# Fetching the rows of each tile's last two tokens by plain copies from SP, beside gathers over 126 partitions

### Which function is being tuned?

```python
scores, idx = top_k(sim, 16)                       # for each of two halves of the key
index = idx0[..., :, None] + idx1[..., None, :] * 128
final_scores, pk_idx = top_k(score, 16)            # of the 16 x 16 sums
final_scores = softmax(final_scores)
ind = indices + head * 128 * 128
k = einsum('bnhk,bnhkd->bnhd', kv_scores, keys_table[ind])
v = einsum('bnhk,bnhkd->bnhd', kv_scores, values_table[ind])
sim = causal(einsum('bihd,bjhd->bhij', q, k))
out = einsum('bhij,bjhd->bhid', softmax(sim), v)   # then the output projection, added to x
```

### Which lines change?

GpSimd's gathers cover partitions 0 to 125. The rows for partitions 126 and 127 are fetched by SP: for each unit and each of the two partitions it loads the 16 indices from `row_index` into registers and issues 16 plain copies of one table row each, at the address in the register. The copies of each partition and head have a semaphore of their own. TensorE and VectorE wait for both of these besides the gathers. SP's loop now goes over two tiles, with the load of x and the store of the result placed between the fetches of the units.

```diff
+BY_ROW = 2
+BY_INDEX = P - BY_ROW
...
+            def fetch_late_rows(s, h):
+
+                sp.wait_ge(index_ready, s + 1)
+                sp.sem_inc(sp_gate, 1)
+                sp.wait_ge(combined, s + 1)
+                sp.sem_inc(sp_gate, 1)
+                for i in range(BY_ROW):
+                    p = BY_INDEX + i
+                    _, picked_rows = nc.values_load_multi_w_load_instructions(
+                        row_index[p:p + 1, h, :], engines=[mybir.EngineType.SP], min_val=0,
+                        max_val=HEADS * NUM_KV - 1,
+                        skip_runtime_bounds_check_because="an index is h * NUM_KV plus two positions below NUM_KEYS")
+                    for k in range(TOPK):
+                        sp.dma_start(rows[p:p + 1, h % RING, k, :], table[bass.ds(picked_rows[k], 1), :]
+                                     ).then_inc(late_rows_in[i][h], 16)
...
+            for h in range(HEADS):
+                fetch_late_rows(h, h)
+            load_x_in(0, 1)
+            with sp.Fori(0, (BATCH * TILES - 2) // 2) as t2:
+                for i in range(2):
+                    t = t2 * 2 + 1 + i
+                    for h in range(HEADS):
+                        fetch_late_rows(t * HEADS + h, h)
+                        if h == HEADS - 3:
+                            store_result(t - 1, i)
+                        if h == HEADS - 2:
+                            result_landed(t - 1)
+                    load_x_in(t, i)
...
                     for k in range(TOPK):
                         pool.indirect_dma_start(
-                            out=rows[:, h % RING, k, :], out_offset=None, in_=table,
-                            in_offset=bass.IndirectOffsetOnAxis(ap=row_index[:, h, k:k + 1], axis=0)
+                            out=rows[0:BY_INDEX, h % RING, k, :], out_offset=None, in_=table,
+                            in_offset=bass.IndirectOffsetOnAxis(ap=row_index[0:BY_INDEX, h, k:k + 1], axis=0)
                         ).then_inc(rows_in[h], 16)
...
                         pe.wait_ge(rows_in[h], (b * TILES + ti + 1) * (16 * TOPK))
+                        for i in range(BY_ROW):
+                            pe.wait_ge(late_rows_in[i][h], (b * TILES + ti + 1) * (16 * TOPK))
...
                         dve.wait_ge(rows_in[h], (b * TILES + ti + 1) * (16 * TOPK))
+                        for i in range(BY_ROW):
+                            dve.wait_ge(late_rows_in[i][h], (b * TILES + ti + 1) * (16 * TOPK))
```

More of the change, by code:

```diff
@@ L202, in build @@
         rows_in = [sem(f"rows_in{h}") for h in range(HEADS)]
+        late_rows_in = [[sem(f"late_rows_in{i}_{h}") for h in range(HEADS)] for i in range(BY_ROW)]
         combined, kv_ready, kq_mm, kq_ready = sem("combined"), sem("kv_ready"), sem("kq_mm"), sem("kq_ready")
@@ L211, in build @@
         dve_own = sem("dve_own")
-        dve_gate, pool_gate = sem("dve_gate"), sem("pool_gate")
+        dve_gate, pool_gate, sp_gate = sem("dve_gate"), sem("pool_gate"), sem("sp_gate")
         block = ctx.enter_context(nc.Block())
@@ new lines, in store_result, with result_landed, load_x_in @@
+            def store_result(t, half):
+                sp.wait_ge(result_ready, t + 2)
+                sp.dma_start(out_tiles[bass.ds(t, 1)].rearrange("a p d -> p (a d)"), result[:, half, :]
+                             ).then_inc(out_stored, 16)
+            def result_landed(t):
+                sp.wait_ge(out_stored, t * 16 + 16)
+                sp.sem_inc(result_stored, 1)
+            def load_x_in(t, j):
+                sp.wait_ge(x1_stats, t + 2)
+                sp.dma_start(x_in[:, j, :], x_tiles[bass.ds(t + 3, 1)].rearrange("a p d -> p (a d)")
+                             ).then_inc(x_in_ready[j], 16)
@@ L251, in _ @@
+            t = BATCH * TILES - 1
+            for h in range(HEADS):
+                fetch_late_rows(t * HEADS + h, h)
+                if h == HEADS - 3:
+                    store_result(t - 1, 0)
+                if h == HEADS - 2:
+                    result_landed(t - 1)
+            load_x_in(t, 0)
+            store_result(t, 1)
+            result_landed(t)
             for j in range(2):
```

### What did one profiled run look like?

How to read it: one execution, slowest core, us unless ns; L and a number is a source line. 1 busy time by engine, 2 the same in 40 slices (tenths; PEclk the granted TensorE clock), 3 DMA queues, 4 the chain that set the end, 5 groups by cost and what they waited for, 6 DMA issues and landing times.

```text
span 10462.4 us, 92615 instructions
## 1 busy us (share of the span) xinstructions
PE 5536.9 (53%) x18140; PEld 3953.8 (38%) x18140; DVE 6454.3 (62%) x31083; ACT 2910.8 (28%) x9670; POOL 7753.1 (74%) x8201
## 2 busy tenths in 40 slices
PE   6455554555555455554555545555455554545555
PEld 3343333333433333333333333333333333333333
DVE  5666666666666666666666666666666666666666
ACT  3222222222222222222222222222222222222222
POOL 2777777777777777777777777777777777777776
PEclk8676776767667677676767767667676776767667
DMA  2333333333333333333333333333333333333333
GB/s 61 106 107 107 106 107 106 106 107 106 106 106 106 107 106 106 107 106 106 106 106 106 107 106 107 106 106 107 106 106 107 106 107 106 106 107 106 107 106 95
DMA packets 422512, 1096.62 MB, mean 105 GB/s; under 512 B 133680, under 2 KB 158896, under 8 KB 421808
## 3 DMA queue, kind: packets, MB, share of 16 engines
q0 software_dynamic: 393216, 1074.27, 36.0%
q1 hardware_dynamic: 28560, 15.15, 0.5%
q10 hardware_dynamic: 160, 1.05, 0.0%
HBM read 1085.74 MB, written 4.19 MB: 104 GB/s over the span
## 4 chain that ended last, share of the span: by engine, by line
POOL 73%; issue 24%; PE 1%; DVE 1%; POOLq 0%; ACT 0%; DMA 0%; DVEq 0%; ACTq 0%; another core or an unknown queue 0%
POOL big L275 73%; PE bank L473 0%; PE bank L500 0%; PE bank L484 0%; POOLq L270 0%; DMA keys_sb<-keys_t 0%; DVE bank L769 0%; POOLq L273 0%; POOLq L271 0%; PE bank L447 0%; ACT big L323 0%; PE bank L455 0%; PE bank L547 0%; DVE h_stats L645 0%; PE bank L533 0%
## 5 line engine op out<-in xcount | busy, mean ns | idle before, releaser
L275 POOL DMA_INDIRECT big<-table,row_index x8192 | 7751.9, 946 | 2677.9 <-issue 2677.3
L533 PE MATMUL bank<-big,diags 128*128 128x256 f32 x8192 | 2903.6, 516 | 1762.2 <-DMA big<-table,row_index 1695.9
L533 PEld LDWEIGHTS bank<-big,diags 128*128 128x128 f32 x8192 | 2125.1, 270 | 2392.4 <-issue 1804.6
L843 DVE TENSOR_TENSOR bank<-bank,causal 128x128 f32<-128x128 f32 x512 | 153.4, 300 | 3263.2 <-PE bank L547 3263.2
L769 DVE SCALAR_TENSOR_TENSOR bank<-big,weight,bank 128x256 f32<-128x256 f32 x3072 | 1505.0, 490 | 107.9
L366 ACT ACTIVATE diags<-ident,weight 128x128 f32<-128x128 f32 x4104 | 1348.5, 390 | 38.3 <-issue 38.3
L407 ACT ACTIVATE probs<-bank,neg_max 128x512 f32<-128x512 f32 (+3 forms) x512 | 269.8, 527 | 3729.5 <-DVE neg_max L846 3729.5
L558 PE MATMUL bank<-ident,probs 128*128 128x128 f32 x1280 | 285.5, 327 | 1445.1 <-DVE probs L838 1444.8
L581 PE MATMUL bank<-ident,k_now 128*128 128x128 f32 x512 | 215.4, 421 | 1524.5 <-ACT v_store L426 1524.5
L558 PEld LDWEIGHTS bank<-ident,probs 128*128 128x128 f32 x1280 | 153.7, 154 | 1665.6 <-DVE probs L838 1665.6
L581 PEld LDWEIGHTS bank<-ident,k_now 128*128 128x128 f32 x512 | 85.2, 166 | 1810.6 <-ACT v_store L426 1810.6
(11 more groups left out here) (120 smaller groups left out, 7714.3 us busy)
## 6 DMA issues: line engine op xcount, KB each, us to landing
big<-table,row_index POOLq DMA_INDIRECT x8192, 2.7
x_in<-x SPq DMA_DIRECT2D x67, 64.0 KB, 2.2
v_store<-x SPq DMA_DIRECT2D x16, 256.0 KB, 2.7
out<-result SPq DMA_DIRECT2D x64, 64.0 KB, 2.0
k_store<-adj SPq DMA_DIRECT2D x1, 1024.0 KB, 10.9
diags<-wqpk_t ACTq DMA_DIRECT2D x1, 512.0 KB, 7.6
keys_sb<-keys_t ACTq DMA_DIRECT2D x1, 512.0 KB, 10.0
wq_sb<-wq SPq DMA_DIRECT2D x1, 512.0 KB, 3.7
```

The source lines that it names most:

```text
L275: pool.indirect_dma_start(out=rows[:, h % RING, k, :], out_offset=None, in_=table, in_offset=bass.IndirectOffsetOnAxis(ap=row_index[:, h, ...
L533: mm(ps_kv[:, 0:2 * P], diags[:, c % 2, k, :], rows[:, (c % HEADS) % RING, DVE_ROWS + k, :], start=(k == 0), stop=False)
```

### How fast was the old version?

| | before |
|---|---|
| time, median of three runs (lowest to highest) | 10463.76 us (10463.02 to 10464.89) |
| span of the profiled execution | 10462.4 us |
| GpSimd (POOL) busy | 7753.1 us, 74% |
| VectorE (DVE) busy | 6454.3 us, 62% |
| TensorE (PE) busy | 5536.9 us, 53% |
| ScalarE (ACT) busy | 2910.8 us, 28% |
| DMA: bytes read from HBM | 1085.74 MB, 104 GB/s over the span |

### What did the forecast say?

The prediction took GpSimd's gathers to bound the kernel: 14 ns less for each of 8,192 gathers, 114 us in all, with the time between gathers unchanged and SP's copies hidden, gave 10,350 us, range 10,300 to 11,500.

### What happened to the run time?

The edit cost 4.2% of the run time.

The kernel became slower: 10,898.99 us (10,896.7 to 10,900.86) against 10,464.19 us for the kernel before on the same chip, a ratio of 1.0415, 95% interval [1.0403, 1.0428], or 434.8 us more. Each of the two times is the median of four executions.

What follows compares the result with a forecast made beforehand.

Steps and rivals of the forecast that it cites:

- What bounds the kernel: Attention part: GpSimd's gathers set the pace, 946 ns each, 20.0 us for a head of a tile; TensorE waits for rows.
- What a gather costs: GpSimd's gathers: 946 ns mostly work per row, so two of 128 rows fewer save 14 ns each, 114 us.
- The rival of 14 engines: Gathers: 126 rows go to 14 engines, nine each; a gather takes 118 ns more, kernel about 11,430 us; chance about 0.1.
- The cost on SP: SP, idle almost all the time: 32 one-row copies for each head take about 15 of 20.0 us; register loads unknown.
- The strongest way to the slow side: SP: a copy costs 0.70 us, not 0.46; 22.4 us a head sets the pace, about 11,470 us; chance about 0.27.

### Why was the prediction wrong?

**What bounds the kernel: right.** The forecast said that GpSimd's gathers set the pace, 20.0 us for the 16 of one head and tile, and counted a change of a gather's time in full, 8,192 times. It was so: 53 ns more from start to start, 8,192 times, is 434 us of the 434.8 us that the kernel lost.

**What a gather costs: this step failed, and with it the sign.** The forecast took a gather's 946 ns as mostly work per row and took 14 ns off for two rows in 128, 114 us in all. Measured, the gather took 997 ns. The main cause of the slowdown is the number of partitions itself: the kernel before with its gathers cut to 126 partitions, and no copy on SP at all, took 10,898.02 us with the same 997 ns, against 10,898.99 us for the whole change. Five sizes of the same gather show the two terms:

| partitions | DMA engines x rows on each | gather, median ns | sum: 946 + 12 for each row on an engine above eight (less below) + 38 if fewer than 16 engines |
|---|---|---|---|
| 128 | 16 x 8 | 946 | 946 |
| 112 | 16 x 7 | 934 | 934 |
| 120 | 15 x 8 | 984 | 984 |
| 126 | 14 x 9 | 997 | 996 |
| 98 | 14 x 7 | 969 | 972 |

The engines are read from the sizes of the gathers' packets. The 12 and the 38 are read from the runs at 112 and 120; the sum comes out within 3 ns at 126 and 98, and the one at 98 was worked out before that run. At the same number of rows on an engine, the step away from 16 engines is 984 - 946 = 38 ns at eight and 969 - 934 = 35 ns at seven. On fewer than 16 engines a row more on each is 984 - 969 = 15 ns from seven to eight and 997 - 984 = 13 ns from eight to nine. So the 51 ns of this change are, as an estimate from these sizes, about 12 for the ninth row on an engine and 38 for leaving two engines out, and at 12 ns a row, 8 x 12 = 96 of the 946 ns go with rows.

That split is argued and not shown. Rows in all, at 12/16 = 0.75 ns each and a fixed 44 ns, would give 968 at 98, closer than the other sum, and 988 at 126, 9 ns too low. But at 126 the ninth row also starts a third packet on each engine, and a price of 9 ns for that would mend it; no run here has a ninth row without a third packet. What GpSimd does in the 38 ns no trace here shows. The packets of these gathers hold small pieces of 4 B besides, as many as if each engine without rows were given one for every row of each other engine. The price does not grow with their number: 38 ns with 8 pieces at 120, 35 ns with 14 at 98.

**The rival of 14 engines: right about the engines, wrong about the price.** It said that 126 rows would go to 14 engines with nine rows each and that GpSimd's time would grow by the ratio 9/8, 118 ns, to 11,430 us, and it was given a chance of 0.1. The packets show the 14 engines: 28 of four rows and 14 of one row for each gather, where 128 partitions have 32 of four rows. The growth is 51 ns. A row more on every engine is worth 12 to 15 ns and not an eighth of 946, and the step away from 16 engines, which the rival did not name, is worth more than that. The Trainium skill, "DMA: Bandwidth & Descriptors", on why a DMA increments its semaphore by 16, states that a transfer, some direct copies apart, goes to the largest number of engines up to 16 that divides the slowest dimension of both its sides. The packets at 98, 120 and 126 partitions agree with it: 14, 15 and 14 engines. That rule could be worked out before the run, so the shape of the gather deserved more weight than a tenth, though the time that the rival gave for it was wrong.

**The cost on SP: right.** The forecast took about 15 us of each 20.0 us for 32 copies, had no row for the register loads, and held that SP would most likely not set the pace. In the changed kernel SP worked about 16.6 us in each unit of 20.9 us and waited 4.3 us for the next indices; a load of 16 indices took 1.24 us, the issue of a copy at a loaded address 225 ns. The strongest way to the slow side, SP at 22.4 us for a head and 11,470 us in all (given 0.27), did not happen. With the copies, their loads and their waits added to full gathers of 128 partitions, the kernel took 10,464.44 us, ratio 1.0001 to before, interval [0.9991, 1.001].

The measured 10,898.99 us lies inside the stated range of 10,300 to 11,500, but on the other side of the old time from the 10,350 that was called likeliest, and the larger of the two slow ways that were named was not the one at work. That the range holds it is luck: it reached so far up for two ways that give about 11,430 and 11,470 us, and neither happened as told.

### What carries over to other kernels?

Before rows are taken off a DMA whose issue keeps an engine busy, as each gather here kept GpSimd for 946 ns, ask how that time depends on rows, and how the new count divides over the DMA engines. Here 112 partitions (16 x 7) were a little faster than 128, while 126, 120 and even 98 were slower. Where the rows are so small a part of the time, trimming each DMA can gain little: an eighth of the rows gave 0.85%. Fewer DMAs would be the thing to try; no run here did.

### What was not expected of the hardware?

- A gather of 98 rows on 14 DMA engines took GpSimd 969 ns, longer than one of 128 rows on 16 engines (946 ns).
- A gather over 126 partitions is made of more pieces than one over 128. By the sizes of its packets it has, beside the 16 packets of 4 B that both have, 126 rows and 18 pieces of 4 B, 144 in all, where the other has 128 rows and nothing more.
- Sixteen rows fewer, still on 16 engines, were worth 12 ns of 946: the kernel went from 10,463.5 to 10,374.84 us, 0.85%, with an eighth of the gathered bytes left out (one execution at 112 partitions).
- SP issued 16,384 copies of 1 KB at loaded addresses beside the gathers, at about 0.52 us each with their loads, and the gathers, over 128 partitions, stayed at 946 ns.
